# Four-layer transformer: another placing of the row maxima, and part of each phase's entry moved into the attention before it

**Trace summary.** How to read it: one execution, slowest core, us unless ns; L and a number is a source line. 1 busy time by engine, 2 the same in 40 slices (tenths; PEclk the granted TensorE clock), 3 DMA queues, 4 the chain that set the end, 5 groups by cost and what they waited for, 6 DMA issues and landing times. The chain is left out here.

```text
span 2390.9 us, 38093 instructions
## 1 busy us (share of the span) xinstructions
PE 2126.1 (89%) x14223; PEld 732.7 (31%) x14223; DVE 1817.0 (76%) x2237; ACT 1710.6 (72%) x3432; POOL 316.7 (13%) x571
## 2 busy tenths in 40 slices
PE   6888989978999999999976959699999999998687
PEld 3332222233222222222225845422222222222365
DVE  6567898717799999999905459588999999995333
ACT  4676868856788888888872523468888888888443
POOL 3211110114000000000004065220000000000122
PEclk9999999989999999999997879899999999999788
DMA  2000000000001000000001100000100000000111
GB/s 66 2 2 1 2 2 1 2 1 1 1 1 41 1 2 1 1 1 1 2 1 60 47 21 1 1 1 1 41 1 2 1 2 1 2 1 1 40 53 53
DMA packets 39203, 27.75 MB, mean 12 GB/s; under 512 B 5005, under 2 KB 35706, under 8 KB 39034
## 3 DMA queue, kind: packets, MB, share of 16 engines
q1 hardware_dynamic: 36986, 21.28, 3.1%
q0 software_dynamic: 2048, 4.20, 0.6%
HBM read 16.88 MB, written 7.86 MB: 10 GB/s over the span
## 5 line engine op out<-in xcount | busy, mean ns | idle before, releaser
L712 DVE TENSOR_REDUCE MX<-PS 128x2 f32<-128x1024 f32 (+2 forms) x1344 | 1525.1, 1181 | 163.8 <-PE PS L640 131.3
L767 ACT ACTIVATE AR<-PS 128x512 f32<-128x512 f32 (+2 forms) x2688 | 1349.0, 589 | 198.0 <-PE PS L660 197.6
L660 PE MATMUL PS<-QT,KT 64*128 64x512 bf16 (+2 forms) x2688 | 812.2, 375 | 79.3 <-ACT AR L767 35.3
L640 PE MATMUL PS<-KT,QT 64*128 64x512 bf16 (+3 forms) x2688 | 845.5, 378 | 31.2 <-DVE MX L712 26.6
L673 PE MATMUL PS<-AR,V 128*9 128x512 f32 (+3 forms) x5376 | 685.4, 582 | 0.8 <-POOL AR L743 0.6
L660 PEld LDWEIGHTS PS<-QT,KT 64*128 64x128 bf16 x2688 | 205.8, 94 | 854.2 <-ACT AR L767 689.7
L640 PEld LDWEIGHTS PS<-KT,QT 64*128 64x128 bf16 x2688 | 192.2, 93 | 247.5 <-DVE MX L712 224.6
L585 PE MATMUL PS<-AR,W2S 128*128 128x512 bf16 x576 | 140.9, 382 | 1.9 <-DVE AR L560 1.4
L673 PEld LDWEIGHTS PS<-AR,V 128*9 128x9 f32 x5376 | 79.8, 88 | 151.9 <-issue 133.0
L750 DVE RECIPROCAL RC<-AR 128x16 f32<-128x16 f32 x48 | 11.7, 244 | 150.5 <-ACT AR L780 150.5
L731 POOL CAST MP<-NM 128x16 bf16<-128x16 f32 x48 | 9.5, 198 | 824.0 <-DVE NM L719 824.0
(11 more groups left out here) (191 smaller groups left out, 1447.0 us busy)
## 6 DMA issues: line engine op xcount, KB each, us to landing
W2S<-in_L_ffn_W_dram SPq DMA_DIRECT2D x16, 256.0 KB, 4.6
QT<-in_L_ffn_W_dram SPq DMA_DIRECT2D x2, 2048.0 KB, 8.2
AR<-slot_in_dram SPq DMA_DIRECT2D x12, 256.0 KB, 4.8
slot_out_dram<-AR SPq DMA_DIRECT2D x48, 64.0 KB, 1.5
slot_in_dram<-QT SPq DMA_DIRECT2D x1, 1536.0 KB, 7.5
QT<-AR SPq DMA_DIRECT2D x96, 6.0 KB
X<-in_L_attn_a_x_dram SPq DMA_DIRECT2D x4, 256.0 KB, 3.9
out_dram<-X SPq DMA_DIRECT2D x1, 1024.0 KB, 5.1
```

Of the source, the lines that this page charges most:

```text
L640: ins = pe.matmul(dst, q, k, start=True, stop=not diagonal)
L660: pe.matmul(dst[:, lo:CHUNK], k, q, start=True, stop=True).then_inc(s["filled"], 1)
L712: dve.tensor_reduce(mx_[:, i % 2, tt, 2 * pair:2 * pair + 2, part], src, AX.X, ALU.max).then_inc(s["max"], 1)
L767: act.activation(dst, SB[n % 3][:, lo:CHUNK], ACT.Exp, scale=SCALE).then_inc(s["drained"], 1)
```

**Timings so far.**

- time, median of 3: 2395.55 us (2392.69 to 2397.73)
- profiled execution's own time: 2392.61 us
- its span in the trace: 2390.9 us
- mean granted TensorE clock: 0.956
- TensorE matmuls busy: 2126.1 us (89%)
- VectorE busy: 1817.0 us (76%)
- ScalarE busy: 1710.6 us (72%)
- GpSimd busy: 316.7 us (13%)
- largest group: VectorE's maxima, x1344: 1525.1 us, 1181 ns each
- next: ScalarE's exponentials, x2688: 1349.0 us, 589 ns each

**Reference program.**

```python
x = x + attention(layernorm(x), causal)               # softmax(QK'/sqrt(8)) V, times Wo'
x = x + ffn(layernorm(x))
x = x + linear_attention(layernorm(x))
x = x + ffn(layernorm(x))

def ffn(x):
    q, k, v = split(ln(x, ln1_g, ln1_b) @ Wqkv + bqkv)
    x = x + softmax(q k' / sqrt(dh)) v @ Wo + bo
    xt = ln(x, ln2_g, ln2_b)
    probs = softmax(xt @ gate_w)                       # one expert of eight for each row
    moe = expert(xt, argmax(probs)) * max(probs)       # gelu(xt W1 + b1) W2 + b2
    rm = gelu(xt @ rW1 + rb1) @ rW2 + rb2              # residual expert, all rows
    coef = softmax(xt @ coef_w + coef_b)
    return x + moe * coef[0] + rm * coef[1]
```

**Change tried.** The step of every unit comes from summed VectorE time (0.115 us and a term for its width) instead of an equal count in each group's window: the list follows the steepest straight lines to the deadlines, and a unit also comes behind the spreads that it reads. In the last steps of each softmax attention, where no unit is left, a list `hand` puts the work of three context chunks between the steps: "keep" (transposes and copy), "out" (times Wo, residual, statistics, normalising) and "turn" (transposes, scaled copy). The fourth chunk goes through the same functions at the beginning of the next phase; where that is an attention, its turn stands behind the first spreads. `project_out` and the entry normalisations of those phases go, the first experts' weights are loaded near the end of the attention, and more semaphores are cleared before the second and third attention.

```diff
-    units, at = [], []
+    units, made = [], [0.0]
     for i, (b, g) in enumerate(groups):
-        first = len(units)
         shapes = []
         for tt in range(CT):
             seen = (CT * b + tt + 1) * P if causal else T
...
                 for pair in range(2):
                     shapes.append((i, tt, pair, part, width, causal and UNIT * part + width == seen))
         units += sorted(shapes, key=lambda u: u[3]) if i == 0 else shapes
-        n = len(units) - first
-        at += [start[i] - keys[b] - GAP + k * keys[b] // n for k in range(n)]
-    for k in range(len(units) - 1, 0, -1):
-        at[k - 1] = min(at[k - 1], at[k])
-    begin = at[0]
+        for u in units[len(made) - 1:]:
+            made.append(made[-1] + 0.115 + 2 * u[4] / 960)
+
+    due = [(start[i] - GAP, made[max(k for k, u in enumerate(units) if u[0] == i) + 1]) for i in range(len(groups))]
+    begin = -keys[0] - GAP
+    at, corner = [], (begin, 0.0)
+    while len(at) < len(units):
+        rate, to = max(((w - corner[1]) / (t - corner[0]), (t, w)) for t, w in due if t > corner[0])
+        while len(at) < len(units) and made[len(at) + 1] <= to[1] + 1e-9:
+            at.append(min(to[0] - 1, math.floor(corner[0] + (made[len(at)] - corner[1]) / rate + 1e-6)))
+        corner = to
...
+    def spread_step(d):
+        return begin + d if d < -begin else 2 * (d + begin)
+
+    spread = {j: spread_step(d) for d, duo in enumerate(duos) for j in duo}
+    for k, (i, tt, pair, part, width, diagonal) in enumerate(units):
+        b, g = groups[i]
+        own = [spread.get((w, 2 * g + pair, c), begin - 1) for w, c in ((0, part), (1, b))]
+        at[k] = max(at[k - 1:k] + [at[k]] + [o + 1 for o in own])
+        assert at[k] < start[i] - GAP
+    tail = at[-1] + 1
...
+    hand = {}
+    for k, op in enumerate((("keep", 0), ("out", 0), ("keep", 1), ("out", 1), ("turn", 0), ("keep", 2), ("out", 2), ("turn", 1), None, None,
+                            ("turn", 2))):
+        hand[tail + 1 + k] = op or ("", 0)
+    return keys, groups, start, steps, units, early, duos, sched, hand
...
+        def pe_keep(self, pe, k, c):
+            if k:
+                pe.wait_ge(self.s["te"], k)
+            for i in range(CT):
+                ins = pe.transpose(bank(self.banks[0])[:, P * i:P * i + P], XH[:, (CT * c + i) * P:(CT * c + i + 1) * P], IDF[:, :])
+            ins.then_inc(self.s["t"], 1)
+
+        def act_keep(self, act, k):
+            act.wait_ge(self.s["t"], k + 1)
+            if k >= 2:
+                act.wait_ge(self.s["o"], k - 1)
+            act.copy(self.kept[k % 2], bank(self.banks[0])).then_inc(self.s["te"], 1)
+
+        def pe_out(self, pe, k):
+            pe.wait_ge(self.s["te"], k + 1)
+            if k:
+                pe.wait_ge(self.s["oe"], k)
+            for i in range(CT):
+                ins = pe.matmul(bank(self.banks[1])[:, P * i:P * i + P], self.kept[k % 2][:, P * i:P * i + P], self.W, start=True, stop=True)
+            ins.then_inc(self.s["o"], 1)
+
+        def dve_out(self, dve, k, c):
+            a = slice(CHUNK * c, CHUNK * c + CHUNK)
+            dve.wait_ge(self.s["o"], k + 1)
+            dve.tensor_tensor(self.dst[:, a], bank(self.banks[1]), self.dst[:, a], ALU.add).then_inc(self.s["oe"], 1)
+            dve.wait_ge(self.s["oe"], k + 1)
+            for i in range(CT * c, CT * c + CT):
+                dve.bn_stats(ST6[:, 6 * i:6 * i + 6], self.dst[:, i * P:(i + 1) * P]).then_inc(self.s["st"], 1)
+            dve.wait_ge(self.s["st"], CT * (k + 1))
+            for i in range(CT * c, CT * c + CT):
+                dve.bn_aggr(MV[:, 2 * i:2 * i + 2], ST6[:, 6 * i:6 * i + 6]).then_inc(self.s["mv"], 1)
+
+        def pool_rstd(self, pool, k, c):
+            v = slice(CT * c, CT * c + CT)
+            var = MV[:, :].rearrange("p (t two) -> p t two", two=2)[:, v, 1]
+            pool.wait_ge(self.s["mv"], CT * (k + 1))
+            if self.twice:
+                pool.tensor_scalar(VE[:, v], var, 1.0 + 1e-5, 1e-10, ALU.mult, ALU.add).then_inc(self.s["ve"], 1)
+            else:
+                pool.tensor_scalar(VE[:, v], var, 1e-5, None, ALU.add).then_inc(self.s["ve"], 1)
+            pool.wait_ge(self.s["ve"], k + 1)
+            pool.tensor_tensor(RSTD[:, v], VE[:, v], MHALF[:, v], ALU.pow).then_inc(self.s["rstd"], 1)
+
+        def dve_norm(self, dve, k, c):
+            dve.wait_ge(self.s["mv"], CT * (k + 1))
+            dve.wait_ge(self.s["rstd"], k + 1)
+            dve.wait_ge(self.s["te"], k + 1)
+            for i in range(CT * c, CT * c + CT):
+                dve.tensor_scalar(XH[:, i * P:(i + 1) * P], self.dst[:, i * P:(i + 1) * P], MV[:, 2 * i:2 * i + 1], RSTD[:, i:i + 1],
+                                  ALU.subtract, ALU.mult).then_inc(self.s["xh"], 1)
+
+        def pe_turn(self, pe, k, c):
+            pe.wait_ge(self.s["xh"], CT * (k + 1))
+            if k:
+                pe.wait_ge(self.s["xt"], k)
+            else:
+                pe.wait_ge(self.s["oe"], 1)
+            for i in range(CT):
+                ins = pe.transpose(bank(self.banks[2])[:, P * i:P * i + P], XH[:, (CT * c + i) * P:(CT * c + i + 1) * P], IDF[:, :])
+            ins.then_inc(self.s["tt"], 1)
+
+        def act_turn(self, act, k, c):
+            act.wait_ge(self.s["tt"], k + 1)
+            act.activation(self.turned(c), bank(self.banks[2]), ACT.Identity, bias=self.bias, scale=self.scale).then_inc(self.s["xt"], 1)
...
+                if not causal:
+                    sp.wait_ge(s["pv"], start[n_groups - 2])
+                    sp.dma_start(W1S.rearrange("p (e f) -> p e f", f=FFN), w1.rearrange("e p f -> p e f")).then_inc(s_w1, 16)
...
+                if ready:
                     dve_value_bias(dve)
-                dve_normalise(dve, 0)
-                dve_stats(dve, 2)
-                dve_normalise(dve, 1)
-                dve_left(dve, 0, 0)
-                dve_left(dve, 0, 1)
-                dve_stats(dve, 3)
-                dve_normalise(dve, 2)
-                dve_third_part(dve, 0)
-                dve_left(dve, 1, 0)
-                dve_left(dve, 1, 1)
-                dve_normalise(dve, 3)
+                    dve_left(dve, 0, 0)
+                    dve_left(dve, 0, 1)
+                    last.dve_out(dve, 0, CHUNKS - 1)
+                    dve_third_part(dve, 0)
+                    dve_left(dve, 1, 0)
+                    dve_left(dve, 1, 1)
+                    last.dve_norm(dve, 0, CHUNKS - 1)
...
+                    op = hand.get(st)
+                    if op and op[0] == "out":
+                        if not causal:
+                            dve.wait_ge(s["u"], TILES + 1)
+                        after.dve_out(dve, op[1], op[1])
+                        after.dve_norm(dve, op[1], op[1])
...
+                    op = hand.get(st)
+                    if op and op[0] == "keep":
+                        after.act_keep(act, op[1])
+                    elif op and op[0] == "turn":
+                        if causal:
+                            act.wait_ge(s_in, 16 * n_rest)
+                        after.act_turn(act, op[1], op[1])
...
+                if ready:
+                    last.pe_keep(pe, 0, CHUNKS - 1)
+                else:
+                    pe_turn(pe, 0)
+                    pe_turn(pe, 1)
...
+                if ready:
+                    last.pe_out(pe, 0)
+                else:
+                    pe_turn(pe, 2)
                 pe_project(pe, 1)
-                pe_turn(pe, 3)
+                if not ready:
+                    pe_turn(pe, 3)
...
+                    if ready and c == 0:
+                        last.pe_turn(pe, 0, CHUNKS - 1)
...
+                    op = hand.get(st)
+                    if op and op[0] == "keep":
+                        if op[1] == 0:
+                            pe.wait_ge(s["max"], len(units))
+                        pe.wait_ge(s["done"], QUADS * (op[1] + 1))
+                        after.pe_keep(pe, op[1], op[1])
+                    elif op and op[0] == "out":
+                        after.pe_out(pe, op[1])
+                    elif op and op[0] == "turn":
+                        after.pe_turn(pe, op[1], op[1])
...
-                norm_pool(pool, s, 1)
+                last.pool_rstd(pool, 0, CHUNKS - 1)
                 pool.memset(RS[0], 0.0).then_inc(s["oh"], 1)
                 pool.memset(RS[1], 0.0).then_inc(s["oh"], 1)
                 pool.memset(END[0], 0.0).then_inc(s["oh"], 1)
                 pool.memset(END[1], 0.0).then_inc(s["oh"], 1)
+                pool.wait_ge(s["g_xh"], CT)
                 pool.tensor_tensor(X[:, :], X[:, :], U[:, :], ALU.add).then_inc(s["xx"], 1)
...
-                norm_dve(dve, s, 0, U, XH)
+                last.dve_out(dve, 0, CHUNKS - 1)
+                last.dve_norm(dve, 0, CHUNKS - 1)
...
+                last.pe_keep(pe, 0, CHUNKS - 1)
+                last.pe_out(pe, 0)
                 for t in range(TILES):
-                    if t % CT == 0:
```

(139 more changed lines are left out.)

1 line of the change is left out of this document (removed).

**Estimate beforehand.** Bounds: VectorE's maxima in the causal phase and the middle of the full attentions, a closed TensorE-ScalarE loop in the tails. Sum: 2395.5 - 15 (placing) - 53 (hand-overs) + 26 (tails) = about 2353.5 us; predicted 2353, range 2331 to 2374.

**After the run.** Faster: a run takes 1.8% less time than it did.

The changed kernel takes 2352.8 us (2351.08 to 2355.95, 4 runs) where the kernel before takes 2396.64 us: a ratio of 0.9821, 95% interval 0.9803 to 0.9838, some 43 us or 1.8% less.

What follows compares the result with a forecast made beforehand.

Steps and rivals of the forecast that it cites:

- The hand-overs: From an attention into the next phase: 19 us off into the next attention, 17 us twice into expert phases, together 53 us.
- The tails: Last steps of three attentions: closed loop of TensorE and ScalarE; each inserted chunk costs some 2.9 us, nine times, 26 us.
- The placing: Causal phase, where the query block grows: spreading bunched VectorE maxima takes back about 5 us at each of three places, 15 us.

**Why the sum came out right, and which of its terms did not.**

The forecast, 2353 us, met the measured 2352.8, but two terms of its sum were mis-sized, and their errors nearly cancelled; a third had part of its cause wrong.

**The main cause.** Most of the 43 us come from the hand-overs, the stretches from the end of a softmax attention to the next attention's first maximum or to the experts' gating. Three quarters of the work there (output projection, residual, normalising, transposes) no longer stands in a stretch of its own, where each engine waits for the one before it. Put between the last steps of the softmax (the tail), it costs there what it takes on TensorE, and some of ScalarE's copies. By the traces the three hand-overs became 18.0, 19.4 and 16.2 us shorter, 53.6 in all, and the three tails 22.2 us longer. With the carrying alone, maxima placed as before, the kernel was 30 us faster (0.9873, interval 0.9856 to 0.9889). Up to 11 us of this come from an addition on GpSimd that starts later, as the next paragraph shows, and some 18 us from the carrying itself; the new placing of the maxima gave another 8. The carrying and the placing timed apart make 39 us together, at the edge of the interval of the whole.

**The hand-overs: right in size.** The forecast took off 19 us into the attention and 17 into each expert phase, 53 in all; the traces show 18.0, 19.4 and 16.2. The reason given was incomplete. All was put down to work carried forward, but in the old expert phases GpSimd's 4.50 us addition X + U ran into VectorE's second eight normalisations, which took 6.42 us instead of 2.14. In the changed kernel this addition waits for the fourth chunk. That one wait, put into the kernel before, made it 11.5 us faster (2380.79 against 2392.24 us; 0.9951, interval 0.9935 to 0.9968), so up to 11 of the 35.6 us at the two expert phases were to be had without carrying anything. The carrying is worth 17.6 us beyond that: the kernel with carrying alone took 2363.22 us. In the trace with the wait the normalising became 4.3 us shorter in each expert phase, and the logits (the matmuls ahead of the gating) 3.1 us shorter in the first phase alone, at a granted clock of 0.96 instead of 0.50; the two hand-overs gained 7.5 and 3.7 us. The Trainium skill (SBUF — State Buffer, section "SBUF: two separate sides") describes the pair of ports that VectorE and GpSimd share as "an exclusive lock, not a bandwidth split". The traces agree: of the sixteen normalisations of the first expert phase of the kernel before the median took 0.33 us and one 4.62 us, about the addition's 4.50.

**The tails: right mechanism, somewhat too dear.** The forecast said that a tail step is a closed loop of TensorE and ScalarE, so that inserted work lengthens it nearly in full, 26 us for nine chunks. When each of the nine projections in the tails of the changed kernel was issued twice, each of their steps grew by 0.89 us, just what the added matmuls took; so the loop is closed. In the causal tail of the changed kernel a chunk between plain steps costs 0.76 us (transposes and copy), 1.10 (projection) and 1.01 (turn), 2.9 us, just what was taken. But the nine took 22.2 us, or 2.5 each: some pieces fell on steps at the borders of groups, which wait for other things as well. So the step of the causal tail that took 4.61 us before, at such a border, takes 3.84 us with a turn in it. The term was 4 us too high.

**The placing: the step that missed.** The forecast took 15 us for spreading the bunched maxima, about 8 us lost at each of the three places where the query block grows, and 5 regained. With the placing alone the kernel was 8 us faster (0.9965, interval 0.9951 to 0.9979), and its trace shows 9.35 us at the end of the placed maxima. Both parts of the estimate were off. The old list put ten units on one step at each place, not the eight of the forecast (steps 4, 32 and 76). The masking instructions on either side show how far the new kernel runs ahead (minus) or behind, in us:

| masked step | before | after | after less before |
|---|---|---|---|
| 0, the first | 63.08 | 70.43 | +7.35 |
| 4 | 75.31 | 83.48 | +8.17 |
| 5, behind the first bunch | 84.23 | 85.52 | +1.29 |
| 31, ahead of the second | 173.11 | 176.53 | +3.42 |
| 36, behind it | 200.98 | 195.02 | -5.96 |
| 71, ahead of the third | 289.10 | 287.96 | -1.14 |
| 80, behind it | 322.50 | 310.86 | -11.64 |
| 140, behind the placed maxima | 465.99 | 456.64 | -9.35 |

The three bunches cost 6.9, 9.4 and 10.5 us, 26.8 and not 24; the same units, put elsewhere, took back 8.2, 2.1, 4.8 and 2.3 us, 17.4 and not 9. The largest of these is ahead of the first step. There the new list issues 24 units instead of 16, five of them on step -8 and six on step -4, and the softmax starts 7.35 us later (7.36 with the placing alone); so the first bunch was only moved forward, and at step 5 nothing had been gained. The error of this term is that each bunch was priced by its stand-still alone, with one common share given back, and the list of new steps was not counted out: it was there to be read in the diff.

**Why the sum held.** The placing gave 6 us less than forecast, the tails cost 4 us less, and the hand-overs met: -9.4 - 53.6 + 22.2 = -40.8 by the traces, against a forecast of -42. That two errors of 6 and 4 us had opposite signs was luck. A sum that comes out is no proof of its terms.

**What to carry to other kernels.**

Work that stands in a chain between two phases can go into the steps of the phase before it, where the engine that does most of it is idle; price it by what it takes on the engines of that step's own loop, and leave only the last piece outside. Before crediting such a move with all that a hand-over gains, look in the old trace for rows there that take far longer than the same operation elsewhere: here one added wait was worth 11 us. When a list of work is levelled, count out where its items land, above all ahead of the first step, since the bunch may only move.

**What the runs showed of the hardware.**

A new list of semaphores has a price at the hand-over. Between the last context and the next attention's first GpSimd instruction pass 4.1 us in the changed kernel, which clears 55 semaphores there (511.4 to 515.5), and 2.7 us in the kernel before between its last addition and the same instruction, with 31 (523.55 to 526.28); where a phase has none to clear, TensorE's first transposes follow the context after 0.7 us. That is an estimate of about 0.06 us for each semaphore, and of 1.4 us for the 24 more. The expert phases of the changed kernel fit it: the first clears none, the second 43, and there 3.7 us pass from the context to the first transposes instead of 0.7. No run changes the number of semaphores alone.

The granted clock went with the time of the same 32 logit matmuls, 3.73 or 6.84 us. In the first expert phase of the kernel with the added wait it was 0.96 over them, nearly all at the higher of the two levels (2.4 GHz), and in the kernel before 0.50, the lower level (1.2 GHz), where TensorE had stood 4.4 us for the normalising just ahead of the last eight transposes. That stand is not the whole cause. In the second expert phase of the kernel with the added wait TensorE ran the same sixteen transposes without it, and the logits still took 6.83 us at 0.50; ahead of these transposes TensorE had stood 9.1 us, and 6.8 us in the first phase. No run shows what made the difference. In the changed kernel the logits too ran at the lower level in both phases, 5.13 us for the first 24 at 0.50.
